# The first query-plus-maximum add moved behind the lead-in of the attention stages

## The diff under test

In each of the four stages one instruction of VectorE, `with_max(0, 0, 0)`, no longer stands between `top(1, 0)` and `top(1, 1)`. It now comes behind the whole lead-in: behind `dense_low` and `stat(2)` where the stage is split (A2, A4, A5), and behind the sum for lambda in A1. Besides, `dense_low` of the second sequence and `stat(2)` have changed places. `stat(2)` is the statistics of the third sequence for its norm. No instruction is added or removed.

```diff
--- before.py
+++ after.py
@@ -1522,11 +1522,9 @@
                         norm(1)
                         if full:
                             norm2(1)
-                    elif (n, h) == (1, 0):
-                        with_max(0, 0, 0)
             if split:
+                dense_low(lead["D1"], 1, lead_bank["D1"])
                 stat(2)
-                dense_low(lead["D1"], 1, lead_bank["D1"])
             if diff:
                 dve.wait_ge(w_in, NWIN)
                 dve.tensor_scalar(outsc[:, :], outsc[:, :], 1.0 - 0.8, None, ALU.mult)
@@ -1534,6 +1532,7 @@
                 dve.memset(wmap[:, :, 0:1], 1.0)
                 dve.wait_ge(w_step, 2)
                 dve.reduce_sum(lams[:, :], lamp[:, :, :].rearrange("p a (h d) -> p (a h) d", d=DH), AX).then_inc(w_step, 1)
+            with_max(0, 0, 0)
             if diff:
                 dve.wait_ge(c_pool, 3)
                 dve.tensor_tensor(lamp[:, 0, 0:NV], lame[:, NV:2 * NV], lame[:, 0:NV], ALU.subtract).then_inc(w_step, 1)
```

## The program it belongs to

```python
x = L0_attn_a_X
x = x + _L0_attn_a_ref(_layernorm(x, axis=-1), ...)   # stage A1, "diff", causal
x = x + _L0_ffn_ref(_layernorm(x, axis=-1), ...)      # F1, routed experts
x = x + _L0_attn_b_ref(_layernorm(x, axis=-1), ...)   # A2, "causal"
x = x + _L0_ffn_ref(_layernorm(x, axis=-1), ...)      # F2
x = x + _L1_attn_a_ref(_layernorm(x, axis=-1), ...)   # A3, one head
x = x + _L1_ffn_ref(_layernorm(x, axis=-1), ...)      # A4, "full", and F3
x = x + _L1_attn_b_ref(_layernorm(x, axis=-1), ...)   # recurrence
x = x + _L1_ffn_ref(_layernorm(x, axis=-1), ...)      # A5, "full", and F4
return x
```

```python
A1 = jnp.einsum('bhqd,bhkd->bhqk', Q1, K1) * scaling
A2 = jnp.einsum('bhqd,bhkd->bhqk', Q2, K2) * scaling
...
attn = jax.nn.softmax(A1, axis=-1) - lam * jax.nn.softmax(A2, axis=-1)
O = jnp.einsum('bhqk,bhkd->bhqd', attn, V)
```

## The kernel as it stood

| what | before |
|---|---|
| median of three runs | 2508.6 us (2505.97 to 2512.19) |
| the profiled execution | 2512.19 us, its span 2510.4 us |
| TensorE (PE) busy | 2223.2 us, 89% |
| VectorE (DVE) busy | 1725.8 us, 69% |
| ScalarE (ACT) busy | 1597.1 us, 64% |
| GpSimd (POOL) busy | 1212.6 us, 48% |
| `with_max` (L1450), all stages | 260 instructions, 108.1 us |
| mean granted TensorE clock | 0.951 of full speed |

### Its profile

One profiled execution on the slowest core, in us unless ns is written; L12 is line 12 of the kernel. 1 busy time (PEld: TensorE's weight loads), 2 busy tenths in 40 slices (PEclk: granted clock), 3 DMA queues, 4 the chain that ended last, 5 costly groups with the idle time before them and its releaser, 6 DMA issues. The chain is left out here.

```text
span 2510.4 us, 59734 instructions
## 1 busy us (share of the span) xinstructions
PE 2223.2 (89%) x19192; PEld 1630.0 (65%) x19192; DVE 1725.8 (69%) x4756; ACT 1597.1 (64%) x3564; POOL 1212.6 (48%) x1722
## 2 busy tenths in 40 slices
PE   7999998899799887999789888899697788888996
PEld 5666665699566655799565555579443455555795
DVE  6677776444578777544567888666788577886666
ACT  5666665377567665577558888644477168887444
POOL 4456665455234555455124566456410334665563
PEclk9999999899799999999889999899898989999998
DMA  8100000322300000322200000223300000001235
GB/s 278 70 6 13 13 13 11 103 65 72 83 2 6 15 16 30 100 69 68 72 5 2 8 17 17 69 65 83 102 1 1 5 2 4 18 17 40 78 82 141
DMA packets 134005, 116.57 MB, mean 46 GB/s; under 512 B 22919, under 2 KB 120213, under 8 KB 131664
## 3 DMA queue, kind: packets, MB, share of 16 engines
q1 hardware_dynamic: 116432, 78.17, 11.1%
q0 software_dynamic: 17280, 34.65, 4.2%
HBM read 58.22 MB, written 56.36 MB: 46 GB/s over the span
## 5 line engine op out<-in xcount | busy, mean ns | idle before, releaser
L1254 ACT ACTIVATE A_Pm<-A_t 128x768 f32<-128x768 f32 (+1 forms) x512 | 468.6, 915 | 149.7 <-PE A_t L1690 145.5
L371 POOL DMA_INDIRECT ybuf<-F_yo,F_idx x284 | 315.3, 1110 | 245.9 <-DVE F_yo L580 150.1
L1442 DVE TENSOR_REDUCE A_padm<-A_s 128x4 f32<-128x1024 f32 x264 | 322.6, 1222 | 62.0 <-PE A_s L1682 60.3
L225 POOL DMA_INDIRECT xbuf<-xs,dst x256 | 270.1, 1055 | 104.5 <-issue 58.4
L741 PE MATMUL F_hb<-F_xT,F_wt 128*128 128x128 f32 x2272 | 305.8, 278 | 1.1 <-issue 0.7
L1133 POOL TENSOR_SCALAR_AFFINE_SELECT A_Pm<-A_Pm 128x512 f32<-128x512 f32 x256 | 167.3, 654 | 285.7 <-ACT A_Pm L1254 284.3
L1717 PE MATMUL A_ot<-A_Pm,A_V 128*32 128x256 f32 (+3 forms) x3640 | 295.0, 388 | 11.4 <-POOL A_Pm L1133 10.0
L1690 PE MATMUL A_t<-A_Q,A_K 32*128 32x256 f32 (+1 forms) x2560 | 304.3, 331 | 0.0
L741 PEld LDWEIGHTS F_hb<-F_xT,F_wt 128*128 128x128 f32 x2272 | 275.5, 191 | 6.8 <-issue 2.6
L753 PE MATMUL F_out<-F_WA,F_g 128*128 x1704 | 246.6, 281 | 6.2 <-DVE F_g L571 3.1
L1682 PE MATMUL A_s<-A_K,A_Q 32*128 32x256 f32 (+1 forms) x1584 | 202.6, 332 | 54.5 <-DVE A_padm L1442 40.9
(11 more groups left out here) (424 smaller groups left out, 4930.5 us busy)
## 6 DMA issues: line engine op xcount, KB each, us to landing
F_xr<-xbuf SPq DMA_DIRECT2D x284, 68.0 KB, 1.9
xbuf<-A_zero SPq DMA_DIRECT2D x16, 1088.0 KB, 16.9
xs<-ybuf SPq DMA_DIRECT2D x32, 512.0 KB, 6.9
ybuf<-F_yo,F_idx POOLq DMA_INDIRECT x284
xbuf<-xs,dst POOLq DMA_INDIRECT x256, 2.6
F_WA<-in_L_ffn_ew SPq DMA_DIRECT2D x2, 2048.0 KB, 9.2
F_WA<-in_L_ffn_ew SPq DMA_DIRECT2D x16, 256.0 KB, 5.6
F_WA<-in_L_ffn_e_gate SPq DMA_DIRECT2D x2, 1024.0 KB, 5.8
```

What stands on the lines that cost most here:

```text
L225: pool.indirect_dma_start(out=G["XBUF"][:, :], out_offset=bass.IndirectOffsetOnAxis(ap=G["dst"][:, t, c:c + 1], axis=0), in_=G["xs"][c][:, ...
L371: pool.indirect_dma_start(out=YBUF[:, :], out_offset=bass.IndirectOffsetOnAxis(ap=idx[n][:, h:h + 1], axis=0), in_=yo[r][:, h, :], in_offs ...
L1254: act.activation(Pm[r][:, j:j + 2, :], tbank[:, :].rearrange("p (j k) -> p j k", j=2)[:, :, 0:PW], ACT.Exp, scale=SCALE).then_inc(t_free, 1)
L1442: last = dve.reduce_max(tops.rearrange("p t j -> p j t"), sbank[:, :].rearrange("p (j t k) -> p j t k", j=2, t=TPS), AX)
```

## A guess before measuring

Only the four attention fills were taken to count, with TensorE's first round waiting for the late with_max. Late starts of 2.6 + 2.6 + 2.8 + 0 = 8.0 us on 2508.6, plus 1 us for the clock, gave 2517.5 us, range 2511 to 2523.

## On the chip

New time over old: 1.0052, so slower.

The change makes the kernel slower: 2522.1 us in place of 2509.2 us (medians of the paired runs), a ratio of 1.0052 with a 95% interval of 1.0040 to 1.0065. That is 13.1 us, between 10 and 16.

What follows compares the result with a forecast made beforehand.

Steps and rivals of the forecast that it cites:

- Which wait ends last: Fills of the attention stages: TensorE's first round needs top(1,1) and with_max; with_max, free before, now ends last, at 1322.5 in A4.
- How late the first round starts: Start of TensorE's first round: 2.6 us late in A4 and A5, 2.8 in A2, about 1.2 in A1.
- The late starts taken at their full 8.0 us: Fills of all four stages: late starts of 2.6 + 2.6 + 2.8 + 0 us counted whole, 8.0 us or 0.32%.
- I see nothing that gives the time back: Rounds behind the fills of A2, A4, A5: they follow one another through TensorE, VectorE and ScalarE, so no delay is recovered.
- The clock term of 1 us: A4's fill, whose matmuls still run at the slow rate: the idle gap may keep TensorE's slower clock on longer, 1 us added.
- A1 absorbs everything: A1's fill: first round about 1.2 us late, but VectorE idles until GpSimd's power at 26.66 anyway, so the loss is 0.
- The strongest way to the other side: Loop behind the fill: not yet bound by TensorE, queues absorb over half the delay, time 2511; chance of within 0.3% 0.42.
- start term: Late first rounds in the fills of A4, A5, A2 and A1: 2.6 + 2.6 + 2.8 + 0 = 8.0 us.

## Review

### Why the prediction was right in direction and within its range, and where it missed

**The main cause.** The change costs 13.1 us (10 to 16) because TensorE stands idle ahead of the first full round of each of the four attention stages, 2.49 us in A2, A4 and A5 and 1.32 us in A1, waiting for the query add (`with_max(0, 0, 0)`), which now stands behind the second half of the dense projection's split (`dense_low`) and the statistics, or behind the lambda sum. With the add moved only to just behind the last maximum of the lead-in, where the longest wait for it was 0.47 us, the kernel took 1.0001 (0.9991 to 1.0011) of the time before. The idle stretch costs in two ways, and by an estimate from the stages' traces they are of about the same size: the rounds start late, some 5 us in all, and TensorE's slow clock lasts longer, some 5.5 us. In A4 the granted clock stayed at 0.50 (1.2 GHz) until 1328, 10.8 us behind the start of the dense projection, where before the change the full clock (1.00, 2.4 GHz) was back after 3.6 us. With two extra, useless matmuls laid into each wait, and the first rounds just as late (4.56 us behind the projection in A4), the kernel took 1.0006 (0.9995 to 1.0017) of the time before in place of 1.0052.

- **Which wait ends last: right.** The prediction read that TensorE's first round needs both the last maximum and the query add, that the add had been free in its old place, and that dense_low can't begin before ScalarE's copy. The trace after names the add as what ends a wait of 2.49 us.
- **How late the first round starts: right.** Forecast were 2.6 us in A4 and 2.8 in A2 (its own rows give 2.74); measured were 2.57 in A4 (4.57 us behind the dense projection in place of 2.00) and 4.56 - 1.87 = 2.69 in A2. In A1 the add was forecast to end at 24.05 and the round to be 1.2 us late; the add ended at 23.97 and the round started at 24.12 in place of 22.90.
- **The late starts taken at their full 8.0 us: too much, in the step "I see nothing that gives the time back".** A late start isn't passed on one to one. Read at the sixteenth query add of a stage, between executions whose full clock came back about equally soon, a start that was some 2.6 us late (3.0 in the A5 reading) cost 1.4 us in A2, 1.8 in A4 and 1.9 in A5: 5.1 us, an estimate from single executions.
- **The clock term of 1 us: far too small.** It was taken as a side effect, without a row on the granted clock. With the first round equally late, or nearly, the longer slow stretch cost 2.25 us in A4, 1.6 in A5 and 1.6 in A1: 5.5 us, again an estimate from single executions. In A4 after the change the second and the third query add were 4.86 us apart, and 3.63 us with the wait filled. The mean granted clock of nine executions after the change was 0.9473, of 28 of the kernel before 0.9503. As time at half clock, 2 x (1 - clock) x time, that is 266 and 249 us; the 16 us more or so are worth 8 us at most, by an estimate that counts half of them as lost. The Trainium skill, "TensorE: Matmul & The Clock Gate", section "Part 1: The HAM clock gate (the "warmup" mystery)", says that the throttled clock is the default and that activity releases it. The traces of A4 agree: the clock was still 0.50 from 1322 to 1328 behind the idle stretch, and 1.00 over the same time where the wait was filled.
- **The slow clock in A2: not lengthened.** There it ended 9.9 us behind the start of the projection before the change and 9.8 after it, in spite of the wait of 2.49 us. In these executions A2 lost by its late start alone.
- **A1 absorbs everything: right for the wait, wrong for the clock.** VectorE waits until 26.66 for GpSimd in both traces, as forecast. But the clock fell at the end of the 1.32 us wait, and the weighted sums of the first round took 2.83 us in place of 1.51. In that execution A1 lost 1.6 us. It isn't certain to: another kernel that does the same in A1 lost 0.1 us there in its profiled execution, its slow stretch being 3.4 us and not 6.8; and with the add right behind the last maximum, where TensorE waited 0.47 us for it, A1 lost 1.8 us, from a slow stretch behind a later wait.
- **The strongest way to the other side** was that the loop takes up more than half of the delay. It took up all of it in A1, nearly half in A2 and about a third in A4 and A5, and the longer slow clock outweighed that.

So 2517.5 us, 4.6 below the measured time, came about by a start term that was too large and a clock term that was too small; that they nearly made up for each other is luck. The exchange of dense_low and the statistics shows no cost by itself: 0.9998 (0.9986 to 1.0011).

Filling the waits brought back 11.5 us, more than the clock's 5.5, and the late starts stayed. The most likely source of the rest is a clock better than that of the kernel before: 0.9516 over ten executions, beside 0.9497 over the 19 of before run with them. In A2 the full clock was back 3.0 us behind the start of the projection in place of 9.9, and A2 got 1.1 us faster than before the change. So the ratio of 1.0006 doesn't mean that a late start costs nothing.

What stays open: the four stages' readings add up to 10.5 us of the 13.1, and the single traces can't assign the rest. The split into 5.1 and 5.5 us rests on one profiled execution of each kernel, and when the full clock comes back differs between kernels without a late add too: in A2 it came back after 9.9 us before the change and after 3.6 with the add right behind the last maximum, 65.29 us to the sixteenth add in place of 67.84.

### What to carry to other kernels

When a change makes TensorE wait at the start of a stage, read the granted clock of that stretch beside the wait. An idle stretch that puts off the return of the full clock can cost more than its own length (4.05 us for a wait of 2.49 in A4), and one that doesn't costs less (1.4 us for 2.49 in A2). A small operation that releases the next stage's first matmul belongs where its engine would wait anyway, ahead of longer work which has an outside wait in it. To tell a late start from its effect on the clock, fill the wait with matmuls into a bank that isn't used yet, and then compare the granted clock with that of the kernel before: the fill can make it better than it was, and so hide what the late start costs.

### What the runs showed of the hardware

A wait doesn't move the clock by its length alone. In A1 after the change the clock halved at the end of a wait of 1.32 us and stayed down for some 7 us:

```profile
22.00:26.00 4.00, 2.67 (x18) 1.69 (x16) 1.96 (x7) 1.08 (x2) 2.27 (x1) 0.76 1.01 123
26.00:30.00 4.00, 4.00 (x16) 1.19 (x12) 2.29 (x11) 1.09 (x2) 3.08 (x3) 0.50 0.59 167
30.00:34.00 4.00, 4.00 (x36) 3.05 (x36) 1.86 (x8) 2.55 (x6) 1.57 (x4) 0.89 1.01 416
```

In the kernel before, a little later in the same fill, TensorE waited longer, 2.63 us, and the clock stayed full:

```profile
28.58 0.39 PE L1676 MATMUL A_s<-A_maskS,A_identb 128*128 128x256 bf16 x2 [2.63 <-DVE A_padm L1440]
```

```profile
26.00:30.00 4.00, 1.42 (x16) 1.05 (x17) 2.62 (x12) 0.72 (x2) 3.07 (x3) 1.00 0.65 157
```

In the kernel with the add right behind the last maximum, though, a wait of 2.59 us at this place was followed by a slow stretch, from 30.3 to 33.8. In A2, after the change, a wait of 2.49 us ahead of the first round left the return of the full clock where it was: 9.8 us behind the start of the dense projection, 9.9 before.

A kernel with more matmuls on the same path was faster: four extra ones in each of four stages brought the time from 1.0052 to 1.0000 of that before. With two extra ones the full clock was back 4.1 us behind the projection in A4, but only after 8.0 us in A5, where the same wait was filled in the same way.
